# A vision block with experts: the front's products in another order, the gates spread in one product

## What was changed

The fillers go from 149 to about half. The embedding's products are made in two halves of 64 output columns each, and the constant products are put between its parts in another order. Among the later front products, some change places; the row products of the group norm's gain and bias leave the early constant products, and the norm's bias products on `h_gn` go behind the group sums. On VectorE, the copy of `b_cen` goes behind the bent product, and the column by which keys are scaled has a semaphore of its own (`p_key`). The gates are written once per block of 32 with a mask, so that one product with 256 columns spreads them instead of four with 64. SyncE's program is unchanged. The diff without its declarations:

```diff
@@ -57,8 +57,7 @@
 BY_TOKEN = 2
 TOKEN_BANK = GATE_BANKS[len(UNITS) % RING]
 
-FILL = dict(start=44, half=7, spin=5, sq=4, k0=6, t=3, v0=15, hsq=3, sd1=4, keys=5, scores=3, stats=8, groups=28, att=6,
-            norm=1)
+FILL = dict(start=38, pair=5, constants=2, v0=2, hsq=1, stats=7, groups=17, att=5, norm=1)
...
@@ -287,8 +289,13 @@
                                     fill=0.0, base=HD - 1, channel_multiplier=-1).then_inc(g_groups, 1)
             nc.gpsimd.memset(prob[:, EXPERTS:], -1.0).then_inc(g_sent, 1)
             pool.wait_ge(g_ident, 1)
-            nc.gpsimd.tensor_copy(replica[:], ident[0:TOK, :].rearrange("p (b r) -> p b r", r=BLOCK).unsqueeze(2)
-                                  .broadcast_to([TOK, BLOCKS, BLOCKS, BLOCK])).then_inc(g_replica, 1)
+            def block_of(b):
+
+                return ident[0:TOK, b * BLOCK:(b + 1) * BLOCK].unsqueeze(1).broadcast_to([TOK, BLOCKS, BLOCK])
+
+            link(nc.gpsimd.tensor_tensor(replica[:], block_of(0), block_of(1), ALU.add))
+            link(nc.gpsimd.tensor_tensor(replica[:], replica[:], block_of(2), ALU.add))
+            nc.gpsimd.tensor_tensor(replica[:], replica[:], block_of(3), ALU.add).then_inc(g_replica, 1)
 
...
@@ -299,7 +306,8 @@
 
             pool.wait_ge(v_bfull, 1)
             pool.wait_ge(v_hscaled, 1)
-            nc.gpsimd.tensor_scalar(h_gn[:], h_scaled[:], b_gn, None, ALU.add).then_inc(g_hgn, 1)
+            pool.wait_ge(v_gn, 1)
+            nc.gpsimd.tensor_scalar(h_gn[:], h_scaled[:], b_full[:], gn_bias, ALU.add, ALU.add).then_inc(g_hgn, 1)
 
...
@@ -354,9 +362,10 @@
             act.wait_ge(p_k, 1)
             act.wait_ge(g_pads, 2)
             nc.scalar.activation(real(kT), images(ps[:, 0, 0:TOK]), ACT.Copy).then_inc(a_k, 1)
-            act.wait_ge(p_v, 1)
+            act.wait_ge(p_key, 1)
             nc.scalar.activation(key_sq[:], ps[:, 5, 0:1], ACT.Square).then_inc(a_key, 1)
             act.wait_ge(v_key, 1)
+            act.wait_ge(p_v, 1)
             nc.scalar.activation(v_pairs[:, :, 0::2, :],
...
@@ -424,6 +433,9 @@
             nc.vector.memset(flat(sd1), 1.0).then_inc(v_pads, 1)
             nc.vector.memset(v_pairs[:].rearrange("p t b d -> p (t b d)"), 0.0).then_inc(v_pads, 1)
 
+            nc.vector.tensor_reduce(block_mask[:], ident[0:TOK, :].rearrange("p (b r) -> p b r", r=BLOCK), AX.X,
+                                    ALU.add).then_inc(v_mask, 1)
+
             dve.wait_ge(in_first, 16)
...
@@ -442,12 +454,12 @@
             dve.wait_ge(a_cog, 1)
             nc.vector.tensor_scalar(w_full[:], w_cog[:, 0:DIM], w_cog[:, DIM:], None, ALU.add).then_inc(v_wfull, 1)
 
-            dve.wait_ge(p_bcen, 1)
-            nc.vector.tensor_copy(b_cen[:], ps[:, 6, 0:1]).then_inc(v_bcen, 1)
-
             dve.wait_ge(a_man, 1)
             dve.wait_ge(p_k0, 1)
             nc.vector.tensor_tensor(bent[:], man[:], ps[:, 5, 0:TOK], ALU.mult).then_inc(v_bent, 1)
+
+            dve.wait_ge(p_bcen, 1)
+            nc.vector.tensor_copy(b_cen[:], ps[:, 6, 0:1]).then_inc(v_bcen, 1)
 
...
@@ -464,9 +476,6 @@
             dve.wait_ge(v_inv, 1)
             dve.wait_ge(p_hfull, 1)
             nc.vector.tensor_tensor(h_scaled[:], ps[:, 7, 0:TOK], inv_sd0[:], ALU.mult).then_inc(v_hscaled, 1)
-            dve.wait_ge(v_center, 1)
-            dve.wait_ge(v_bfull, 1)
-            nc.vector.tensor_scalar(center_gn[:], center[:], gn_gain, None, ALU.mult).then_inc(v_cgn, 1)
             dve.wait_ge(in_second, 16)
             nc.vector.tensor_scalar(bq_one[:], mats[:, C_HEADS], mats[:, C_BQ], None, ALU.mult).then_inc(v_bq, 1)
...
@@ -492,12 +501,19 @@
                                         ps[:, score_bank(t), 0:TOK].rearrange("p (j q) -> p j q", q=SEQ), over,
                                         ALU.mult).then_inc(v_attn, 1)
 
+            dve.wait_ge(p_gn, 1)
+            nc.vector.tensor_copy(gn_cols[:], ps[:, 7, 0:2]).then_inc(v_gn, 1)
+
             dve.wait_ge(p_av, 1)
             link(nc.vector.tensor_scalar(att_copy[:, 1, :], ps[:, 6, 0:SEQ], 1.0, None, ALU.mult, ALU.add,
                                          accum_out=sums_gn[:, 0, 1:2]))
             nc.vector.scalar_tensor_tensor(out=att_sq[:, 1, :], in0=att_copy[:, 1, :], scalar=1.0,
                                            in1=att_copy[:, 1, :], op0=ALU.mult, op1=ALU.mult,
                                            accum_out=sums_gn[:, 1, 1:2]).then_inc(v_stats, 1)
+
+            dve.wait_ge(v_center, 1)
+            dve.wait_ge(v_gn, 1)
+            nc.vector.tensor_scalar(center_gn[:], center[:], gn_gain, None, ALU.mult).then_inc(v_cgn, 1)
 
             dve.wait_ge(p_groups, 1)
...
@@ -539,7 +555,11 @@
             nc.vector.reciprocal(top_inv[:], top_sum[:])
             link(nc.vector.scalar_tensor_tensor(out=chosen[:], in0=repl[:, 0:EXPERTS], scalar=-1.5,
                                                 in1=prob[:, 0:EXPERTS], op0=ALU.is_lt, op1=ALU.mult))
-            nc.vector.tensor_scalar(gate[:], chosen[:], top_inv[:], None, ALU.mult).then_inc(v_gate, 1)
+            dve.wait_ge(v_mask, 1)
+            nc.vector.scalar_tensor_tensor(out=gate[:], in0=chosen[:].unsqueeze(1).broadcast_to([TOK, BLOCKS, EXPERTS]),
+                                           scalar=top_inv[:],
+                                           in1=block_mask[:].unsqueeze(2).broadcast_to([TOK, BLOCKS, EXPERTS]),
+                                           op0=ALU.mult, op1=ALU.mult).then_inc(v_gate, 1)
 
             def hidden(n):
...
@@ -584,32 +604,34 @@
                 for _ in range(FILL[name]):
                     mm(ps[:, bank, 384:512], filler, filler, start=True, stop=True)
 
-            def embed(k, last=None):
-
-                chunk = embed_in[:, E_CHUNK[k]]
-                ins = mm(ps[:, 0, 0:TOK], chunk[:, TOK:], chunk[:, 0:TOK], start=(k == 0), stop=(k == KCHUNKS - 1))
-                if last is not None:
-                    ins.then_inc(last, 1)
-
-            keep_clock("start")
-            for part in range(len(EMBED_LOADS)):
+            def product(out_ap, weights, moving, start, stop):
+
+                mm(out_ap[0:COLS], weights[:, 0:COLS], moving, start=start, stop=stop)
+                return mm(out_ap[COLS:], weights[:, COLS:], moving, start=start, stop=stop)
+
+            def embed(part):
+
                 pe.wait_ge(in_embed[part], 16)
                 for k in range(EMBED_START[part], EMBED_START[part + 1]):
-                    embed(k, p_x if k == KCHUNKS - 1 else None)
-                if part == 0:
-                    keep_clock("half")
-                if part == 1:
-                    pe.wait_ge(in_first, 16)
-                    pe.wait_ge(in_coord, 16)
-                    both, one_row = mats[:, A_LNB].broadcast_to([DIM, 96]), coord[0:1, W_ONES]
-                    mm(ps[:, 6, 0:96], mats[:, A_WOUT], both, start=True, stop=False)
-                    mm(ps[:, 6, 0:96], coord[0:1, W_BOUT], one_row.broadcast_to([1, 96]), start=False, stop=False)
-                    pe.wait_ge(in_gn, 16)
-                    mm(ps[:, 6, 48:96], gn[:, 1, :], one_row.broadcast_to([1, 48]), start=False, stop=True)
-                    mm(ps[:, 6, 96:144], gn[:, 0, :], one_row.broadcast_to([1, 48]), start=True, stop=True).then_inc(p_bias, 1)
-                    mm(ps[:, 1, 0:DIM], coord[0:COORD, W_CT], coord[0:COORD, W_MAN], start=True, stop=True)
-                    mm(ps[:, 1, DIM:DIM + 1], coord[:, W_MAN], coord[:, W_BC], start=True, stop=True).then_inc(p_man_w, 1)
-                    keep_clock("half")
+                    chunk = embed_in[:, E_CHUNK[k]]
+                    last = product(ps[:, 0, 0:TOK], chunk[:, TOK:], chunk[:, 0:TOK], k == 0, k == KCHUNKS - 1)
+                return last
+
+            keep_clock("start")
+            embed(0)
+            keep_clock("pair")
+            embed(1)
+
+            pe.wait_ge(in_coord, 16)
+            mm(ps[:, 1, 0:DIM], coord[0:COORD, W_CT], coord[0:COORD, W_MAN], start=True, stop=True)
+            mm(ps[:, 1, DIM:DIM + 1], coord[:, W_MAN], coord[:, W_BC], start=True, stop=True).then_inc(p_man_w, 1)
+            pe.wait_ge(in_first, 16)
+            both, one_row = mats[:, A_LNB].broadcast_to([DIM, 96]), coord[0:1, W_ONES]
+            mm(ps[:, 6, 0:96], mats[:, A_WOUT], both, start=True, stop=False)
+            mm(ps[:, 6, 0:96], coord[0:1, W_BOUT], one_row.broadcast_to([1, 96]), start=False,
+               stop=True).then_inc(p_bias, 1)
+            keep_clock("constants")
+            embed(2).then_inc(p_x, 1)
 
             pe.wait_ge(a_man_w, 1)
             mm(ps[0:SPINOR, 1, 0:TOK], coord[:, W_SPIN], coord[:, W_BC].broadcast_to([COORD + 1, TOK]), start=True,
@@ -617,34 +639,30 @@
             pe.wait_ge(v_center, 1)
             pe.wait_ge(v_og, 2)
             mm(ps[:, 2, 0:DIM + 1], center[:], w_og[:], start=True, stop=True).then_inc(p_cog, 1)
-            keep_clock("spin")
             pe.wait_ge(v_x, 1)
```

(66 more changed lines are left out.)

## What the kernel has to compute

```python
x = patches @ W_patch + b_patch + pos_embed
K0 = jnp.sum(jnp.square(x @ W_spinor + b_spinor), axis=-1)
x_enh = ((x @ W_coord + b_coord) @ W_embed + b_embed) * K0[..., None] + x
h = (layernorm(x_enh) * ln_gamma + ln_beta) @ W_out + b_out
...
attn = einsum(Q, K) * decay                      # of layernorm(h), 8 heads
h = h + groupnorm(einsum(attn, V)) * gn_w + gn_b
x2 = layernorm(h)
gate = top6(softmax(x2 @ Wr)), divided by its sum
out = h + x2 + sum of shared experts(x2) + sum over e of expert_e(x2) * gate[:, e]
...
```

## Baseline

| | before |
|---|---|
| median of 3 runs | 67.8 us (67.69 to 69.23) |
| the profiled execution's own time | 68.81 us |
| its span, slowest core (all cores) | 67.0 us (64.2 to 67.0) |
| TensorE busy | 60.0 us (90%) |
| VectorE, ScalarE, GpSimd busy | 30.7, 18.0, 20.5 us |
| granted TensorE clock, mean of each core | 1.000 |
| fillers (L585) | 149, 13.4 us with overlap |
| first, last expert product | 24.41 us, about 64.5 us |
| transfers | 14.22 MB, busy to about 51 us |

### Its profile

The page is one execution under the profiler, slowest core; times in us unless marked ns, Lnnn a source line. Parts: engine busy times, 40 slices in busy tenths (PEclk is TensorE's granted clock), DMA queues, the critical chain, the costliest instruction groups (busy, mean ns, idle before and its releaser), DMA issues.

```text
span 67.0 us, 2490 instructions; the slowest of 8 cores (64.2 to 67.0 us)
## 1 busy us (share of the span) xinstructions
PE 60.0 (90%) x1085; PEld 56.7 (85%) x1085; DVE 30.7 (46%) x91; ACT 18.0 (27%) x43; POOL 20.5 (31%) x34
## 2 busy tenths in 40 slices
PE   5999999999999999999999948995399969999960
PEld 5999987799878998989999938994399869999930
DVE  3531021308562525739999340843073634655220
ACT  0600015033584541943321303030123120342000
POOL 5800410000200002044797260516033606283300
PEclk9999999999999999999999999999999999999999
DMA  0797389999999999999999999999992000000001
GB/s 0 179 190 239 51 227 270 167 291 283 292 301 321 312 342 341 326 317 357 325 330 341 314 345 334 343 312 336 284 262 94 10 5 10 0 10 0 0 0 30
DMA packets 5470, 14.22 MB, mean 212 GB/s; under 512 B 616, under 2 KB 1355, under 8 KB 5460
## 3 DMA queue, kind: packets, MB, share of 16 engines
q1 hardware_dynamic: 5296, 13.98, 68.9%
q10 hardware_dynamic: 164, 0.09, 0.5%
HBM read 14.02 MB, written 0.05 MB: 210 GB/s over the span
## 4 chain that ended last, share of the span: by engine, by line
PE 89%; issue 6%; DVE 1%
PE ps L714 33%; PE ps L715 19%; PE ps L585 17%; PE ps L590 2%; PE ps L764 2%; PE ps L687 1%; PE ps L635 1%; PE ps L619 1%; PE ps L690 1%; PE ps L679 1%; PE ps L630 1%; PE ps L623 1%; PE ps L627 1%; PE ps L606 1%; PE ps L674 1%
## 5 line engine op out<-in xcount | busy, mean ns | idle before, releaser
L714 PE MATMUL ps<-x2T,raw_w 128*64 128x98 f32 x248 | 28.9, 248 | 1.3 <-issue 1.3
L715 PE MATMUL ps<-x2T,raw_w 128*64 128x98 f32 x248 | 29.1, 248 | 0.7 <-issue 0.7
L714 PEld LDWEIGHTS ps<-x2T,raw_w 128*64 128x64 f32 x248 | 23.2, 136 | 3.6 <-issue 3.4
L715 PEld LDWEIGHTS ps<-x2T,raw_w 128*64 128x64 f32 x248 | 23.3, 136 | 0.9 <-issue 0.9
L715 PE MATMUL ps<-gated,raw_w 128*64 128x98 f32 x124 | 18.1, 247 | 1.8 <-issue 1.8
L322 POOL TENSOR_TENSOR gated<-hid,spread 128x490 f32<-128x490 f32 (+2 forms) x14 | 14.5, 1033 | 17.0 <-DVE hid L550 16.8
L714 PE MATMUL ps<-gated,raw_w 128*64 128x98 f32 x124 | 18.0, 247 | 0.0
L550 DVE TENSOR_TENSOR hid<-silu,ps 128x490 f32<-128x490 f32 (+3 forms) x15 | 8.9, 597 | 14.3 <-ACT silu L400 14.2
L400 ACT ACTIVATE silu<-ps 128x490 f32<-128x490 f32 (+2 forms) x14 | 7.5, 532 | 25.6 <-PE ps L715 25.6
L585 PE MATMUL ps<-const-bfloat16-1.0 128*128 128x128 bf16 x149 | 13.4, 247 | 0.8 <-PEq L814 0.8
L715 PEld LDWEIGHTS ps<-gated,raw_w 128*64 128x64 f32 x124 | 12.9, 137 | 0.0
(11 more groups left out here) (186 smaller groups left out, 67.6 us busy)
## 6 DMA issues: line engine op xcount, KB each, us to landing
raw_w<-in_experts SPq DMA_DIRECT2D x31, 384.0 KB, 15.0
raw_w<-in_experts SPq DMA_DIRECT2D x1, 768.0 KB, 6.6
embed_in<-in_embed SPq DMA_DIRECT2D x2, 226.0 KB, 3.8
embed_in<-in_embed SPq DMA_DIRECT2D x1, 253.5 KB, 5.2
mats<-in_mats SPq DMA_DIRECT2D x1, 226.0 KB, 5.3
mats<-in_mats ACTq DMA_DIRECT2D x1, 65.0 KB, 3.5
out_t<-out_sb SPq DMA_DIRECT2D x1, 49.0 KB
coord<-in_coord ACTq DMA_DIRECT2D x1, 18.2 KB
```

The source lines that it names most:

```text
L714: mm(out_ap[0:COLS], weights[:, 0:COLS], moving, start=start, stop=stop)
L715: return mm(out_ap[COLS:], weights[:, COLS:], moving, start=start, stop=stop)
```

## Measured

New time over old: 0.974, so faster.

The change made the kernel faster: the ratio of the times is 0.974 (95% interval 0.969 to 0.979), so 67.8 us become about 66.0 us, a gain of 1.8 us where 4.8 us had been forecast. The ratio is taken over the executions near the fastest of each kernel, which are 6 of the 28 of the changed one (66.0 to 66.9 us), so executions in which its cores lost clock are mostly outside it. The medians over 26 executions of each kernel are 67.66 us after and 68.61 us before: by them the gain is 0.95 us, or 1.4%.

A forecast was written before the change was run, and what follows sets the result against it. TensorE was taken to bound the kernel throughout: a chain of small products until about 24.5 us, then streamed expert products. From 67.8 us, 5.5 us saved and 0.7 us given back made 63.0 us, range 61.5 to 65.5 us.

The forecast's parts named there:

- Embedding: Front: last embedding product, started at 9.15 us, comes near 7.1 us with new order and fewer fillers; saves 2.1 us.
- Bent product: Front: four fillers before its gate product and an unrelated VectorE copy leave the path; saves about 1.1 us.
- Keys, scores and attention: Front: fillers moved before the keys, norm's row products among attention products, earlier key column; saves 1.2 us.
- Group norm and second norm: Front: shorter filler run in the group norm and earlier second norm; saves 0.4 us.
- Spread of the gates: Gate spread: eight passes taking 1.03 us become two passes of 256 columns at 0.35 us; saves 0.7 us.
- Pauses of the expert stream: Expert stream: late instructions stall TensorE; an earlier stream puts one more stall inside the transfers; costs 0.7 us.
- The clock: Front: with about half the fillers gone, clock falls to half over several microseconds, eating the 4.8 us; ends at 68 us.
- almost one for one: Whole kernel: TensorE bounds it and no transfer holds the expert stream, so front savings move the end nearly fully.

## Looking back

### Why the prediction was right in direction and wrong in size

Main cause of the outcome: the kernel got faster because the front's chain of products became 3.5 us shorter, and that took the new order and the thinned fillers together. From xT to the first expert product a core with full clock needs 14.74 us before, 14.57 us with all of the change but the filler counts (new order, halved embedding products, spread in one product, 149 fillers), 13.33 us with the old order and the 78 thin fillers, and 12.02 us with both. In the time of the kernel the order without the thinning gave nothing (ratio 0.999, interval 0.994 to 1.003). The thin fillers alone made it slower, 72.49 against 69.31 us in the median, as most cores then ran the front at half clock. Both together gave 0.974. The thin fillers let the products run as soon as their inputs are there. That the clock mostly holds with them in the new order goes with real products standing where fillers had been: on a core that kept its clock TensorE was busy for 7.90 of the 8 us from 9 to 17 us, and with the thin fillers in the old order for 6.02 of the 7 us from 9 to 16 us. But a core that lost its clock near 17.4 us had been busy for the same 7.90 us, so what decides it isn't shown. The halved embedding products and the single spread product were not tried apart from the order.

The forecast was 4.8 us: 5.5 us saved, 0.7 us given back. Term by term:

- **Embedding, forecast 2.1 us, measured 0.77 us. This step failed.** The forecast read the last embedding product at 9.15 us on the slowest core and put it near 7.1 us after. But that core was late by half a microsecond: its xT was at 9.67 us, the median of the eight at 9.15 us. And the products that the change puts ahead of the last part take 1.53 us (6.44 to 7.97 us), so the product starts at 7.97 us though its input lands at 7.07 us. The forecast had left them too little time.
- **Bent product, forecast 1.1 us, measured 1.37 us** between xT and bent: right in mechanism, a little small; 0.22 us more came between bent and hid_h.
- **Keys, scores and attention, forecast 1.2 us, measured 1.21 us** (0.79 and 0.42 us).
- **Group norm and second norm, forecast 0.4 us, measured -0.1 us. This step failed in its reading.** A run of fillers in the chain of waits was taken for what holds the next product. But before, `att_norm` was ready at 23.12 us on the slowest core and the product on it started at 23.25 us: the chain through ScalarE and VectorE sets that time, and the fillers only fill it. With the thin fillers in the old order this stage took 2.44 us instead of 2.47 us, with TensorE idle for 0.46 us ahead of that product.
- **Spread of the gates, forecast 0.7 us, measured 0.40 us.** One product of 256 columns in two passes holds the chain for 0.63 us, not the 0.35 us put down for it; it was 1.03 us before.
- **Pauses of the expert stream, forecast 0.7 us more, measured 2.0 us more (2.70 to 4.68 us on cores with full clock, in one execution of each kernel). The step failed in its count: one more pause was forecast, and there are four where before had one to three, 2.25 on average.** That pauses are instructions coming late was right. They stay, 3.3 to 5.3 us in sum, when every product reads weights that landed long before, and they go to zero in both kernels when only a third of the weights is moved, with the same instructions. Each ends mostly 1.3 to 1.5 us after a 16 KB instruction packet, and from one to the next lie 5.60 us of work. In the kernel before such packets start 6.2 to 7.3 us apart (median 6.7 us, all cores) while the weights are moved and no pause has come yet, so a packet's 5.60 us of work ends sooner than the next packet comes, and any lead is used up. The 3.5 us that the stream now spends more inside the transfers, which end near 52 us in both kernels, are half a packet, or about 0.6 us by an estimate from these numbers. The rest goes with a smaller lead at the start: the first pause comes 6.45 us into the stream on each of the four cores with full clock, and came 14.9 to 20.5 us into it before. What sets the lead stays open. It is not the start alone: with all of the change but the filler counts the stream starts when it did before (23.84 us), and the pauses sum to 3.5 us.
- **The clock, forecast only as the way to end not faster at 68 us; it came in part.** Full before, it fell to half on three of eight cores, for 3.4 to 6.8 us, and cost such a core 1.4 to 2.3 us in the front. In the six executions behind the ratio 11 of 48 core times of the changed kernel show a lowered clock, and in all 28 it is 88 of 224; for the kernel before it is 1 of 64 in comparable executions and 14 of 168 in all those taken beside the experiments. The kernel's time is that of the slowest of eight cores, so it matters although most cores keep theirs.

The two lines behind the reading of the group norm, from the timelines of the slowest core of the kernel before:

```profile
22.87 0.25 DVE L512 TENSOR_SCALAR att_norm<-att_cen,r_gn 128x49 f32<-128x49 f32 x1
23.25 0.41 PE L706 MATMUL ps<-att_norm,center_gn 128*128 128x98 f32 x2
```

The stages of one execution sum to 0.77 + 1.37 + 0.22 + 1.21 - 0.10 + 0.40 = 3.87 us saved, less 1.98 us of pauses: 1.9 us. That this is near the measured 1.8 us is in part luck, since the sum holds no term for the clock and compares one execution of each kernel. The averages over several executions give the account better. With a third of the weights moved in both kernels, cores at full clock took 62.18 and 58.45 us, a gap of 3.7 us. With all of them, it was 65.64 and 63.28 us, a gap of 2.4 us, so by this estimate the transfers take 1.4 us of the saving, through the pauses and through a stream that runs a little slower beside them. The kernels' times differ by 1.8 us, and the 0.6 us that are left go at the slowest core, mostly with its clock as it seems; this part was not measured by itself. So what the front saves did not move the end almost one for one, as the forecast had it: of 3.7 us, 1.8 us reached it.

The Trainium skill, in "Runtime: NRT & Kernel Launch", section "Instruction fetch mechanics", says that an engine's instructions are refilled in blocks of 16 KiB by its own DMA queue while it executes, and that the cost of crossing a block is "mostly hidden". The packets of 16 KB agree. The cost is hidden in the two runs with a third of the weights moved, and not with all of them, where it is 2.7 us before and 4.7 us after; here the measurement decides.

### What to carry to other kernels

Fillers and the order of urgent products are one design: reordered without thinning they gave nothing, thinned without reordering they cost 4.6%, together they gave 2.6% (1.4% in the median of all executions). Before a filler run on the chain of waits is priced as a saving, look when the operand of the product behind it is ready, and read the start of a stage on all cores, not on the slowest one. When a stage that streams instructions under heavy transfers is made to start sooner, price its pauses by the time it spends inside the transfers and by how far into the stream the first one comes, as part of the saving comes back there.

### What the runs showed of the hardware

- Instruction packets come later while other transfers run. With the weights moving at about 330 GB/s they started 6.2 to 7.3 us apart in the kernel before, ahead of any pause, and TensorE paused for up to 2.6 us at a time, at fixed places of its program. With a third of the weights moved, over before 30 us, they started 3.7 to 6.2 us apart and it never paused.
- A granted clock of half (1.2 GHz) came near 17.4 us, in a stretch that shows TensorE busy throughout, on some cores and not on others that ran the same work; with more idle time between products (the thin fillers in the old order) it came as early as 9.5 us and lasted up to 20.5 us. It also came at 10.3 us on one core of the changed kernel with a third of the weights moved.
- With the transfers cut the expert stream without its pauses is itself faster, 35.4 against 36.4 us in the changed kernel and 35.8 against 36.5 us in the one before. What causes this last difference was not tried.
